# A retention phase re-planned: scores in two pairs of heads, the normalization moved from ScalarE to VectorE, no ranks in the planner

## The chip, the cores and the metric

One Trainium2 chip, one of its cores. The time is the device time of one execution in microseconds (us). The engines are TensorE (PE, matmuls; PEld is its weight loads), VectorE (DVE), ScalarE (ACT), GpSimd (POOL) and SyncE (SP, which issues the DMAs). They run side by side, each in the order of its own instructions, and wait for each other at semaphores.

## The reference

A decoder layer of three parts over x of 4 x 1024 x 512: attention, retention against a context, and a feed-forward part with fake quantization; a layer norm follows each. Only the middle part is touched. Cut to it:

```python
q, k, v = heads of query @ W_Q, key @ W_K, value @ W_V      # 16 heads of 32
q, k = _xpos(q), _xpos(k, downscale=True)                   # rotary with a scale
sim = einsum('bhnd,bhsd->bhns', q, k) * decay_mask          # gamma_h ** (n - s), causal
ret = einsum('bhns,bhsd->bhnd', sim, v)
ret = (ret - mu) / sqrt(var + 1e-5)                         # per head
gate = silu(query @ g_w.T + g_b)
out = ret * gate @ out_w.T + out_b
x = layernorm(x + out)                                      # feeds the last part
# the last part begins with: scale = sigmoid(clip) * max(abs(x)) / 127
```

## The kernel before

Three phases run one after the other with a barrier between: attention, retention (`retention_phase`, names r_...), feed-forward. In the retention phase each batch of 1024 rows is done in two halves of 512 rows, so there are 8 halves; a half has 4 units of 4 heads each (128 of the 512 features), so there are 32 units.

- Context rows come in tiles of 128. They are split into a high and a low fp16 half (`split`: ACT makes the high, DVE the low); K and V of the tile are three fp16 products each (high x high, low x high, high x low), 12 matmuls of 512 columns. They are cut into three parts of four matmuls (K.0, K.1, K), so that the planner can put other work between. K is turned with a rotary table (DVE, POOL), transposed on PE (kt) and split again; the running state S of each head is a product of K and V (S) that is masked by DVE and added by POOL.
- For each unit: Q is a product, is rotated (DVE stream shuffle and product with cos, POOL product with sin and sum), then split: ACT makes qh, DVE makes ql. The scores A are 48 matmuls on 32 rows each: for 4 chunks of 128 rows, for 3 split products, for 4 heads. A head has 32 features, so the four heads stand in four row groups of PE and write to four different PSUM banks. DVE multiplies each head's scores by the decay mask (AD, four per unit). R adds the state's share and the product with V, then the group norm (sq, var, sd, ri, rx, rt), the gate and z.
- For each half: four output tiles (out), the sum with x, bn_stats and bn_aggr on DVE, one square root on ACT (norm), and then per tile the normalization (tn), the store to DRAM, and the maximum of the absolute values (am), which the last phase needs.

PSUM has six banks for all products (`pj`), and two for R. The order of every engine is written out beforehand by a planner, `retention_plan`, with class `Flow`: it plays the phase with an assumed length for each piece of work and a condition for its start, and the order in which pieces start becomes the order of instructions. For an engine with several pieces ready, `pick` takes the one of lowest rank (the table RANK), else the first that came. The lengths and ranks are not in the program that runs; only the order is.

## Time and profile before

| | us |
|---|---|
| median of 3 runs (2022.48 to 2023.19) | 2023.17 |
| the profiled execution | 2022.48 |
| its span, first to last instruction | 2020.3 |
| PE busy over the span | 1751.9 (87%) |
| DVE, POOL, ACT busy | 1437.0, 1163.1, 1060.0 |
| retention phase (instructions of it) | about 1030 to 1650 |
| PE, DVE, ACT, POOL busy from 1035 to 1650 | 567.5, 450.7, 268.9, 391.9 |

Busy time is summed over an engine's instructions, overlaps counted once. PE matmuls are pipelined, so one that is shown with 0.38 us may have the next start 0.215 us behind it. The 2.2 us between span and time lie around the program. The clock of PE was granted in full in nearly the whole phase.

### The profile page before, as it was taken

What the parts mean: (1) busy time and instruction counts of PE and PEld (TensorE: products, weight loads), DVE (VectorE), ACT (ScalarE), POOL (GpSimd) and SP (SyncE); (2) the same over time, 40 slices, a digit from 0 to 9 for tenths busy, and PEclk for the clock granted to TensorE, in tenths of its full rate; (3) what the DMA queues carried; (4) which work ended last, traced back from release to release, by engine and by line L of the source; (5) the groups of instructions that cost most, each with busy time, mean ns of one, the idle gap of its engine ahead of it and who ended that gap; (6) DMA issues with size and microseconds to landing.
All of it is one profiled execution on the core that took longest, in us unless ns stands there. A gap on an engine that the chain in (4) does not pass through costs nothing. (4 is left out here: it accounts for less than half of the span.)

```text
span 2020.3 us, 34892 instructions
## 1 busy us (share of the span) xinstructions
PE 1751.9 (87%) x12594; PEld 823.5 (41%) x12594; DVE 1437.0 (71%) x2607; ACT 1060.0 (52%) x1845; POOL 1163.1 (58%) x1053
## 2 busy tenths in 40 slices
PE   3988999989999999996759999999999936789786
PEld 1433444334443344432225555555555512344332
DVE  4678756886578756777336777877777747777698
ACT  3346555565546555565413443454455428666695
POOL 4058877597787877597826667667667620000043
PEclk9998999999999999997779999999999967999898
DMA  5133101231112111212150211211121133241264
GB/s 187 33 106 121 35 26 54 70 98 32 44 60 74 51 28 53 68 58 86 42 182 22 64 57 45 69 64 59 48 90 40 37 131 146 100 156 42 79 242 164
DMA packets 112723, 159.71 MB, mean 79 GB/s; under 512 B 23337, under 2 KB 65833, under 8 KB 111657
## 3 DMA queue, kind: packets, MB, share of 16 engines
q1 hardware_dynamic: 107176, 148.98, 22.3%
q10 hardware_dynamic: 5376, 8.52, 1.4%
q8 instruction: 100, 1.64, 0.3%
q14 instruction: 71, 0.57, 0.1%
HBM read 98.31 MB, written 33.82 MB: 65 GB/s over the span
## 5 line engine op out<-in xcount | busy, mean ns | idle before, releaser
L1030 DVE TENSOR_REDUCE a_nm<-a_mx 128x1 f32<-128x512 f32 (+3 forms) x768 | 389.0, 549 | 162.8 <-PE a_mx L1214 131.7
L1103 POOL TENSOR_TENSOR a_P<-a_P 128x512 f32<-128x512 f32 (+3 forms) x266 | 271.6, 1051 | 121.0 <-PE a_o L1243 102.9
L861 ACT ACTIVATE a_P<-a_mx 128x512 f32<-128x512 f32 (+3 forms) x470 | 213.6, 498 | 183.2 <-PE a_mx L1231 99.1
L1228 PE MATMUL a_mx<-a_Qs,a_Ks 128*128 128x512 f16 (+3 forms) x768 | 232.7, 338 | 25.4 <-DVE a_nm L1030 12.9
L1210 PE MATMUL a_mx<-a_Ks,a_Qs 96*128 96x512 f16 (+3 forms) x768 | 235.0, 333 | 20.5 <-DVE a_nm L1030 13.3
L2478 POOL TENSOR_TENSOR f_xr<-f_xr,f_sg 128x512 f32<-128x512 f32 x32 | 46.8, 1471 | 315.5 <-DVE f_sg L2451 313.9
L1103 POOL TENSOR_TENSOR a_P<-a_P,share 128x512 f32<-128x512 f32 (+3 forms) x178 | 177.6, 1026 | 19.0 <-ACT share L861 10.2
L861 ACT ACTIVATE share<-a_mx 128x512 f32<-128x512 f32 (+3 forms) x298 | 131.1, 486 | 107.3 <-PE a_mx L1231 61.0
L1908 PE MATMUL r_pj<-share,r_cth 128*128 128x512 f16 x512 | 163.4, 382 | 17.0 <-DVE r_ctl L1731 16.1
L1908 PE MATMUL r_pj<-r_xTh,share 128*128 128x512 f16 x512 | 159.1, 379 | 4.7 <-DVE r_xTl L1768 4.4
L1228 PEld LDWEIGHTS a_mx<-a_Qs,a_Ks 128*128 128x128 f16 x768 | 73.4, 100 | 173.4 <-issue 87.4
L1243 PE MATMUL a_o<-a_P,a_V 128*32 128x512 f32 (+3 forms) x940 | 126.6, 525 | 18.5 <-ACT a_P L861 17.8
L1103 POOL TENSOR_TENSOR share<-share,a_P 128x512 f32<-128x512 f32 (+3 forms) x120 | 113.7, 972 | 12.2 <-ACT a_P L861 6.3
L1210 PEld LDWEIGHTS a_mx<-a_Ks,a_Qs 96*128 96x128 f16 x768 | 74.1, 98 | 112.4 <-DVE a_nm L1030 37.5
L1128 PE MATMUL a_mx<-share,a_wkh 128*128 128x512 f16 x256 | 82.5, 383 | 33.4 <-DVE share L902 32.1
L1214 PE MATMUL a_mx<-a_mqk,a_identb 128*128 128x128 bf16 x512 | 110.5, 222 | 0.0
L1231 PE MATMUL a_mx<-a_mkq,a_identb 128*128 128x128 bf16 x512 | 109.9, 226 | 0.0
L2531 PE MATMUL f_pj<-f_wd,f_hq 128*128 128x512 bf16 x352 | 88.3, 410 | 22.6 <-ACT f_hq L2337 22.6
L1114 POOL TENSOR_TENSOR a_Ol<-a_on,a_Oh 128x512 f16<-128x512 f32 x32 | 38.3, 1198 | 118.8 <-ACT a_Oh L878 118.6
L2513 PE MATMUL f_pj<-f_xqT,f_wg 128*128 128x512 bf16 x352 | 95.9, 397 | 11.7 <-DVE f_wu L2409 6.9
L1128 PE MATMUL a_mx<-share 128*128 128x512 f16 x384 | 99.6, 385 | 1.5 <-ACT a_tmp L838 1.4
L2513 PE MATMUL f_pj<-f_xqT,f_wu 128*128 128x512 bf16 x352 | 95.7, 397 | 4.1 <-DVE f_h L2432 4.1
(259 smaller groups left out, 4247.7 us busy)
## 6 DMA issues: line engine op xcount, KB each, us to landing
f_xr<-x_scratch SPq DMA_DIRECT2D x64, 256.0 KB, 4.0
a_stage<-in_xT SPq DMA_DIRECT2D x24, 512.0 KB, 4.2
h_scratch<-f_h SPq DMA_DIRECT2D x3, 2816.0 KB, 9.1
f_h<-h_scratch SPq DMA_DIRECT2D x3, 2816.0 KB, 9.6
a_Ks<-a_kph SPq DMA_DIRECT2D x256, 32.0 KB, 1.9
a_Qs<-a_qph SPq DMA_DIRECT2D x256, 32.0 KB, 1.9
a_xt<-in_x ACTq DMA_DIRECT2D x32, 256.0 KB, 3.3
x_scratch<-a_xt SPq DMA_DIRECT2D x32, 256.0 KB, 2.5
```

Source lines behind the costliest of these rows:

```text
L861: act.activation(Pf[pf.at[key]][:, off:512], pb[:, off:512], ACT.Exp).then_inc(p_exp, 1)
L1030: dve.tensor_reduce(nm[:, col:col + 1], bank_of(it)[:, 0:n], AXX, ALU.max).then_inc(max_dve, 1)
L1103: pool.tensor_tensor(total[:, off:512], total[:, off:512], Pf[pf.at[key]][:, off:512], ALU.add).then_inc(add_pool, 1)
L1128: m = pe.matmul(out, u, v, start=(n == 0), stop=(n == 11))
L1210: m = pe.matmul(pb[:, 0:n], Qs[s][0:96, j, qt * P:(qt + 1) * P], Ks[s][0:96, j, hf * 512:hf * 512 + n], start=True, stop=not diag)
L1214: m = pe.matmul(pb[:, n - P:n], identb[:, :], mqk[:, :], start=False, stop=True)
L1228: m = pe.matmul(pb[:, off:512], Ks[s][:, j, kt * P:(kt + 1) * P], Qs[s][:, j, qb * 512 + off:(qb + 1) * 512], start=True, stop=not diag)
L1231: m = pe.matmul(pb[:, off:off + P], identb[:, :], mkq[:, :], start=False, stop=True)
L1243: m = pe.matmul(o[32 * j:32 * j + 32, off:512], V[b % 2][:, kt, (4 * g + j) * HD:(4 * g + j + 1) * HD], Pf[pf.at[(u, qb, j, kt)]][:, off:5 ...
L1908: m = pe.matmul(out, u, v, start=(i == 0), stop=(i == 11))
L2513: m = pe.matmul(bank[pj.at[(name, *key)]][:, :], ww[:, k, i * P:(i + 1) * P], xqT[blk % 2][:, k, :], start=(k == 0), stop=(k == 3))
L2531: mm = pe.matmul(bank[pj.at[it]][:, :], hq[m % 2][:, i, k * P:(k + 1) * P], wd[:, i, :], start=(i == 0), stop=(i == IT - 1))
```

## The change

1. The scores of a unit are issued in two runs, heads 0 and 1, then heads 2 and 3, each with 24 matmuls. A run needs two free banks instead of four. `a_mm` is counted twice a unit.
2. The normalization `tn` is no longer an ACT activation with scale rs and bias -mean*rs, but a DVE tensor_scalar (y - mean) * rs. The small DVE product that made -mean*rs (`mr`) is gone. In the plan the four `tn` of a half come first, then the four maxima `am`.
3. RANK is gone, and some assumed lengths are others. The order of all engines changes with this; the orders of the two other phases stay the same.

```diff
-RANK = {("DVE", "ql"): 0, ("DVE", "Q"): 0, ("POOL", "Q"): 0, ("POOL", "Qd"): 0, ("ACT", "Q"): 0, ("DVE", "am"): 2}
...
-            put("ACT", ("split", b, t), 0.55, lambda: put("DVE", ("split", b, t), 1.0, split),
+            put("ACT", ("split", b, t), 0.55, lambda: put("DVE", ("split", b, t), 0.62, split),
...
-        heads = [("AD", *u, j) for j in range(4)]
-
-        def made():
-            done.add(("A", *u))
-            for key in heads:
-                put("DVE", key, 0.62, lambda key=key: (give(key), done.add(key)), lambda: was("R", n - 2))
-        pe_item(A, place, ("A", *u), 0.95, made, lambda: bank_ok("AD", 4) and has(
-            ("ql", *u), *(("kt", b, 4 * hf + i) for i in range(4))), lambda: [take(key) for key in heads])
+        def pair(pr):
+            heads = [("AD", *u, j) for j in (2 * pr, 2 * pr + 1)]
+
+            def made():
+                if pr:
+                    done.add(("A", *u))
+                for key in heads:
+                    put("DVE", key, 0.62, lambda key=key: (give(key), done.add(key)), lambda: was("R", n - 2))
+            pe_item(A, place + 0.1 * pr, ("A", *u, pr), 0.85, made, lambda: bank_ok("AD", 2) and has(
+                ("ql", *u), *(("kt", b, 4 * hf + i) for i in range(4))), lambda: [take(key) for key in heads])
+        pair(0)
+        pair(1)
...
         def scale():
             for i in range(4):
-                put("ACT", ("tn", b, hf, i), 0.55, lambda i=i: scaled(i))
-
-        def scaled(i):
-            put("SP", ("tn", b, hf, i), 0.5, lambda: after(1.8, lambda: stored(i)))
-            put("DVE", ("am", b, hf, i), 0.6, lambda: done.add(("am", b, hf, i)))
+                put("DVE", ("tn", b, hf, i), 0.45, lambda i=i: put("SP", ("tn", b, hf, i), 0.5, lambda: after(1.8, lambda: stored(i))))
+            for i in range(4):
+                put("DVE", ("am", b, hf, i), 0.6, lambda i=i: done.add(("am", b, hf, i)))
...
-            elif kind == "tn":
-                b, hf, k = key
-                w.wait_ge(rs_dve, 2 * num[("norm", b, hf)])
-                act.activation(yt[k][:, :], yt[k][:, :], ACT.Identity, bias=mr[:, k:k + 1], scale=rs[:, k:k + 1]
-                               ).then_inc(tn_act, 1)
...
-                if n > 1:
-                    w.wait_ge(tn_act, 4 * (n - 1))
                 dve.reciprocal(rs[:, 0:4], sd[:, 0:4]).then_inc(rs_dve, 1)
-                w.wait_ge(rs_dve, 2 * n - 1)
-                dve.scalar_tensor_tensor(mr[:, 0:4], ag[:, 0:4, 0], -1.0, rs[:, 0:4], ALU.mult, ALU.mult).then_inc(rs_dve, 1)
+            elif kind == "tn":
+                b, hf, k = key
+                w.wait_ge(rs_dve, num[("norm", b, hf)])
+                dve.tensor_scalar(yt[k][:, :], yt[k][:, :], ag[:, k, 0:1], rs[:, k:k + 1], ALU.subtract, ALU.mult
+                                  ).then_inc(tn_dve, 1)
...
-                for j in range(4):
+                heads = (2 * pr, 2 * pr + 1)
+                for j in heads:
                     w.wait_ge(*after(("AD", b, hf, g, j)))
...
-                        for j in range(4):
+                        for j in heads:
```

On PE, ahead of the fourth unit's scores of the third half: r_V,r_kdr is the product for the state, r_cth and r_ctl are the parts of K, r_xrow the transposed rows of x, r_qh and r_ql the scores. Before:

```order
L1940 MATMUL r_pj<-r_V,r_kdr 128x128 x4
L1908 MATMUL r_pj<-share,r_cth 128x512
L1908 MATMUL r_pj<-share,r_ctl 128x512
L1908 MATMUL r_pj<-share,r_cth 128x512 x2
L1908 MATMUL r_pj<-share,r_ctl 128x512
L1908 MATMUL r_pj<-share,r_cth 128x512 x2
L1908 MATMUL r_pj<-share,r_ctl 128x512
L1948 MATMUL r_pj<-r_identf,r_xrow 128x128 x4
L1968 MATMUL r_pj<-r_qh,r_kTh 128x128 x4
L1968 MATMUL r_pj<-r_ql,r_kTh 128x128 x4
L1968 MATMUL r_pj<-r_qh,r_kTl 128x128 x4
```

The same place now, where the first pair starts:

```order
L1897 MATMUL r_pj<-r_xTl,share 128x512
L1929 MATMUL r_pj<-r_V,r_kdr 128x128 x4
L1958 MATMUL r_pj<-r_qh,r_kTh 128x128 x2
L1958 MATMUL r_pj<-r_ql,r_kTh 128x128 x2
L1958 MATMUL r_pj<-r_qh,r_kTl 128x128 x2
```

The pair comes right after the state product; the K parts and the transposes moved behind it. Twelve rows of the first pair later, its end and the start of the second:

```order
L1958 MATMUL r_pj<-r_ql,r_kTh 128x128 x2
L1958 MATMUL r_pj<-r_qh,r_kTl 128x128 x2
L1897 MATMUL r_pj<-share,r_cth 128x512
L1897 MATMUL r_pj<-share,r_ctl 128x512
L1897 MATMUL r_pj<-share,r_cth 128x512 x2
L1937 MATMUL r_pj<-r_identf,r_xrow 128x128 x4
L1958 MATMUL r_pj<-r_qh,r_kTh 128x128 x2
L1958 MATMUL r_pj<-r_ql,r_kTh 128x128 x2
```

A part of K and a transpose stand between the pairs. Over the phase the order has 54 separate runs of scores where there were 32: 10 second pairs follow the first at once, 22 do not.

On DVE, after the last output tile of the half before: r_rs is the reciprocal of the deviations, r_yt the rows normalized, amax the maxima, r_sqT and r_vs the variance piece, r_ctl the low half of the context, r_kTl that of K transposed, r_kvm the state's mask, r_rex and r_xTl pieces of the group norm and of x. Before:

```order
L1835 RECIPROCAL r_rs<-r_sd 128x4
L1837 SCALAR_TENSOR_TENSOR r_mr<-r_ag,r_rs 128x4
L1842 TENSOR_REDUCE amax<-r_yt 128x1 x4
L1801 STREAM_TRANSPOSE r_sqT<-r_sq 128x512
L1805 TENSOR_REDUCE r_vs<-r_sqT 128x16
L1786 TENSOR_TENSOR r_ql<-r_q,r_qh 128x512
L1731 SCALAR_TENSOR_TENSOR r_ctl<-r_cst,r_cth 128x512
L1810 RECIPROCAL r_rv<-r_rv 128x16
L1753 TENSOR_TENSOR r_kTl<-r_pj,r_kTh 128x4x128
L1768 SCALAR_TENSOR_TENSOR r_xTl<-r_pj,r_xTh 128x4x128
L1762 TENSOR_TENSOR r_kvm<-r_pj,r_blk 128x512
```

And now:

```order
L1821 RECIPROCAL r_rs<-r_sd 128x4
L1825 TENSOR_SCALAR r_yt<-r_yt,r_ag,r_rs 128x512 x4
L1831 TENSOR_REDUCE amax<-r_yt 128x1 x4
L1789 STREAM_TRANSPOSE r_sqT<-r_sq 128x512
L1793 TENSOR_REDUCE r_vs<-r_sqT 128x16
L1719 SCALAR_TENSOR_TENSOR r_ctl<-r_cst,r_cth 128x512
L1774 TENSOR_TENSOR r_ql<-r_q,r_qh 128x512
L1741 TENSOR_TENSOR r_kTl<-r_pj,r_kTh 128x4x128
L1798 RECIPROCAL r_rv<-r_rv 128x16
L1750 TENSOR_TENSOR r_kvm<-r_pj,r_blk 128x512
L1756 SCALAR_TENSOR_TENSOR r_xTl<-r_pj,r_xTh 128x4x128
L1782 TENSOR_TENSOR r_AD<-r_pj,r_Dm 128x512 x2
```

Four pieces came in ahead of the maxima, the small product left, and the low half of the context moved ahead of the low half of Q.

## Rows read from the trace of the kernel before

**Rows 1.** Windows of the phase: length, busy us of PE, PEld, DVE, ACT, POOL; clock, DMA

```profile
1085.00:1605.00 520.00, 503.60 (x4786) 284.46 (x4785) 404.01 (x697) 240.07 (x368) 351.64 (x273) 1.00 0.17 54
1614.00:1650.00 36.00, 14.63 (x104) 6.84 (x92) 17.81 (x33) 10.50 (x16) 11.16 (x10) 0.76 0.22 74
```

**Rows 2.** waits of PE from 1080 to 1605: us in total, times, longest

```profile
PE r_pj L1968 <- DVE r_kvm L1762: 6.8, 7, 1.1
PE r_pj L1908 <- DVE r_xTl L1768: 4.4, 6, 1.3
PE r_pj L1968 <- DVE r_ql L1786: 1.5, 3, 0.5
```

**Rows 3.** timeline of PE around the scores of one unit: start us, us, engine, line

```profile
1180.53 0.38 PE L1908 MATMUL r_pj<-share,r_ctl 128*128 128x512 f16 x1
1180.75 0.59 PE L1908 MATMUL r_pj<-share,r_cth 128*128 128x512 f16 x2
1181.27 0.23 PE L1968 MATMUL r_pj<-r_qh,r_kTh 32*128 32x128 f16 x4
...
1181.90 0.22 PE L1968 MATMUL r_pj<-r_qh,r_kTl 32*128 32x128 f16 x4
1182.06 0.39 PE L1908 MATMUL r_pj<-share,r_zl 128*128 128x512 f16 x1
```

**Rows 4.** timeline of DVE at the end of one half

```profile
1263.30 0.17 DVE L1835 RECIPROCAL r_rs<-r_sd 128x4 f32<-128x4 f32 x1
...
1265.18 2.80 DVE L1842 TENSOR_REDUCE amax<-r_yt 128x1 f32<-128x512 f32 x4 [0.88 <-ACT r_yt L1721]
1267.90 0.70 DVE L1801 STREAM_TRANSPOSE r_sqT<-r_sq 128x512 f32<-128x512 f32 x1
...
1269.24 1.75 DVE L1786 TENSOR_TENSOR r_ql<-r_q,r_qh 128x512 f16<-128x512 f32 x1
1270.91 0.68 DVE L1731 SCALAR_TENSOR_TENSOR r_ctl<-r_cst,r_cth 128x512 f16<-128x512 f32 x1
1271.67 0.62 DVE L1753 TENSOR_TENSOR r_kTl<-r_pj,r_kTh 128x512 f16<-128x512 f32 x1
1272.81 0.68 DVE L1762 TENSOR_TENSOR r_kvm<-r_pj,r_blk 128x512 f32<-128x512 f32 x1
```

**Rows 5.** tensor_scalar of the other phases: by group (mean ns); by line (min/median/max)

```profile
L1079 DVE TENSOR_SCALAR a_xt<-a_xt,a_ag,a_rs 128x512 f32<-128x512 f32 x32 | 26.0, 872 | 0.2
...
L2466 DVE TENSOR_SCALAR f_xr<-f_xr,f_ag,f_rs x32: 532/536/1510, 1928.3 to 2015.7; 128x512 f32<-128x512 f32 x32
```

**Rows 6.** timeline of DVE (two bursts) and POOL (beside the second)

```profile
618.99 3.05 DVE L1079 TENSOR_SCALAR a_xt<-a_xt,a_ag,a_rs 128x512 f32<-128x512 f32 x4
...
814.51 4.11 DVE L1079 TENSOR_SCALAR a_xt<-a_xt,a_ag,a_rs 128x512 f32<-128x512 f32 x4
...
813.93 4.41 POOL L1103 TENSOR_TENSOR a_P<-a_P,share 128x384 f32<-128x384 f32 x4 [2.14 <-ACT share L861]
```

**Rows 7.** timeline of PE ahead of the fourth unit's scores

```profile
1267.41 0.60 PE L1948 MATMUL r_pj<-r_identf,r_xrow 128*128 128x128 f32 x4
1267.85 0.38 PE L1908 MATMUL r_pj<-r_xTl,share 128*128 128x512 f16 x1
...
1273.74 0.24 PE L1968 MATMUL r_pj<-r_qh,r_kTh 32*128 32x128 f16 x4 [1.04 <-DVE r_kvm L1762]
```

**Rows 8.** timeline of POOL, last Q piece of that half

```profile
1265.59 1.27 POOL L1877 TENSOR_TENSOR r_q<-r_q 128x512 f32<-128x512 f32 x1
```

**Rows 9.** timeline of DVE ahead of the last unit's scores

```profile
1609.78 0.13 DVE L1835 RECIPROCAL r_rs<-r_sd 128x4 f32<-128x4 f32 x1
...
1612.52 0.68 DVE L1786 TENSOR_TENSOR r_ql<-r_q,r_qh 128x512 f16<-128x512 f32 x1
```

**Rows 10.** timeline at the phase's end, DVE and ACT

```profile
1643.66 0.18 DVE L1835 RECIPROCAL r_rs<-r_sd 128x4 f32<-128x4 f32 x1 [0.36 <-ACT r_sd L1717]
...
1644.07 2.93 ACT L1721 ACTIVATE r_yt<-r_yt,r_mr,r_rs 128x512 f32<-128x512 f32 x4 [0.44 <-DVE r_mr L1837]
```

More of the change, by code:

```diff
@@ L155, in pick @@
     def pick(self, engine):
-        held, best = set(), None
+        held = set()
         for piece in self.ready[engine]:
@@ L160, in pick @@
             if kind not in held and (piece[3] is None or piece[3]()):
-                rank = self.rank.get((engine, kind), 1)
-                if best is None or rank < best[0]:
-                    best = (rank, piece)
+                self.ready[engine].remove(piece)
+                return piece
             held.add(kind)
-        if best:
-            self.ready[engine].remove(best[1])
-        return best and best[1]
+        return None
     def run(self, pick_pe):
@@ L1330, in k_made @@
         def k_made():
-            put("DVE", ("K", b, t), 1.5, k_out, lambda: n < 1 or has(("ktmm", n - 1), ("kd", n - 1)))
+            put("DVE", ("K", b, t), 1.85, k_out, lambda: n < 1 or has(("ktmm", n - 1), ("kd", n - 1)))
         def k_out():
@@ L1397, in made @@
         def made():
-            put("DVE", ("Q", *u), 1.4, out, lambda: was("qd", n - 1) and was("ql", n - 1))
+            put("DVE", ("Q", *u), 1.25, out, lambda: was("qd", n - 1) and was("ql", n - 1))
         def out():
             give(("Q", *u))
-            put("POOL", ("Q", *u), 2.55, turned)
+            put("POOL", ("Q", *u), 2.45, turned)
         def turned():
-            put("POOL", ("Qd", *u), 1.36, lambda: done.add(("qd", *u)), lambda: was("R", n - 2))
-            put("ACT", ("Q", *u), 0.53, lambda: put("DVE", ("ql", *u), 1.05, lambda: done.add(("ql", *u))), lambda: was("A", n - 2))
+            put("POOL", ("Qd", *u), 1.21, lambda: done.add(("qd", *u)), lambda: was("R", n - 2))
+            put("ACT", ("Q", *u), 0.53, lambda: put("DVE", ("ql", *u), 0.62, lambda: done.add(("ql", *u))), lambda: was("A", n - 2))
         product(QG, places, "Q", u, lambda: has(*(("xT", *u[:2], k) for k in range(4))), made)
@@ L1445, in rt @@
             done.add(("rt", *u))
-            put("POOL", ("zg", *u), 1.4, gated, lambda: has(("G", *u)))
+            put("POOL", ("zg", *u), 1.21, gated, lambda: has(("G", *u)))
         def gated():
@@ L1466, in landed @@
         def landed():
-            put("POOL", ("y", *key), 1.43, lambda: done.add(("y", *key)))
+            put("POOL", ("y", *key), 1.21, lambda: done.add(("y", *key)))
         def made():
             done.add(("outmm", *key))
-            put("DVE", ("out", *key), 1.5, out, lambda: has(("y", *key)))
+            put("DVE", ("out", *key), 1.75, out, lambda: has(("y", *key)))
         def out():
@@ L1476, in out @@
             if k == 3:
-                put("ACT", ("norm", b, hf), 2.8, lambda: put("DVE", ("norm", b, hf), 0.3, scale))
+                put("ACT", ("norm", b, hf), 2.8, lambda: put("DVE", ("norm", b, hf), 0.12, scale))
         def scale():
             for i in range(4):
-                put("ACT", ("tn", b, hf, i), 0.55, lambda i=i: scaled(i))
-        def scaled(i):
-            put("SP", ("tn", b, hf, i), 0.5, lambda: after(1.8, lambda: stored(i)))
-            put("DVE", ("am", b, hf, i), 0.6, lambda: done.add(("am", b, hf, i)))
+                put("DVE", ("tn", b, hf, i), 0.45, lambda i=i: put("SP", ("tn", b, hf, i), 0.5, lambda: after(1.8, lambda: stored(i))))
+            for i in range(4):
+                put("DVE", ("am", b, hf, i), 0.6, lambda i=i: done.add(("am", b, hf, i)))
         def stored(i):
@@ L1569, in retention_phase @@
     st, ag = sb("st", [P, 4, 6], F32), sb("ag", [P, 4, 2], F32)
-    sd, rs, mr = (sb(n, [P, 4], F32) for n in ("sd", "rs", "mr"))
+    sd, rs = sb("sd", [P, 4], F32), sb("rs", [P, 4], F32)
     bank, ret = ph.banks("pj", 6), ph.banks("rt", 2)
@@ L1681, in scalar @@
                 if n > 2:
[L1682 removed]
+                    w.wait_ge(a_mm, 2 * (n - 2))
                 act.activation(qh[n % 2][:, :], q1[:, :], ACT.Copy).then_inc(q_hi, 1)
@@ L1789, in vector @@
                 i = num[("R", b, hf, g)]
-                w.wait_ge(a_mm, num[("A", b, hf, g)])
+                w.wait_ge(a_mm, num[("A", b, hf, g, j // 2)])
                 w.wait_ge(const_in, NCONST)
```

13 lines of the change are left out of this document (5 added, 8 removed).

## The prediction

> **What bounds the kernel now.** Read the 40 slices and the windows first: the change touches only the retention phase, from about 1030 to 1650 us. In its even part PE is busy for 503.6 of 520 us at the full granted clock, DVE for 404 (78%), POOL for 352, ACT for 240 [rows 1]. PE sets the pace; what it idles is 16.4 us in 520. The waits say how: the scores of a unit (line 1968) wait 6.8 us in seven pieces for a bank that DVE empties late, 1.5 us for the low half of Q; queries and gates wait 4.4 us for the transposed rows [rows 2]. The last 36 us are another thing: PE is busy for 14.6, and a chain over DVE, ACT, POOL and back decides. So in the even part an added PE microsecond costs one, a DVE microsecond costs only where PE waits for it, and in the tail it is the other way round.
>
> **Scores in two pairs.** The timeline around one unit's scores shows full-array matmuls of 512 columns starting every 0.215 us (1180.53, then two from 1180.75, of which the second starts at about 1180.965), then twelve rounds of four from 1181.27, the last at 1181.90, then the next product at 1182.06 [rows 3]. A round comes every 0.0557 us, which is a quarter of 0.215 (0.054): 128 columns at one column per 0.42 ns. So the four heads of a round run beside each other, and twelve rounds cannot be shorter with two heads in each. A pair costs as much as four did: 12 x 0.0557 = 0.67 us. Around it stand 0.09 us (1181.18 would have been the next start, 1181.27 was) and 0.12 us (1181.94 to 1182.06), together 0.21 us for going into the narrow rows and out.
> There are 32 units, so 32 x 0.67 = 21.4 us of second pairs. The order shows 54 runs of scores where 32 were: 22 second pairs stand apart, with products between, and pay 22 x 0.21 = 4.6 us more; 10 follow the first at once. Sum 26.0 us, less the last unit's 0.67 + 0.21, since PE waits there anyway: **25.2 us**. Bounds: below, 0.054 a round and no switch cost is 20; above, 27. The masks (four DVE pieces a unit) keep their number, and two can start when the first pair is done.
>
> **Two free banks instead of four.** The 6.8 us are waits for a free bank. They, and the other 9.6 us, can shrink, and PE's longer work gives the others time: between 0 and -16. But the DVE burst below ends at the same place, so the 6 waits in the even part go over into the next term; of the rest I take **-5 us** (half of 9.6).
>
> **Normalization from ACT to DVE.** Once per half (8 times) DVE now does, in one row: reciprocal, four tensor_scalar, four maxima, and only then the variance piece, the low half of ctx, the low half of Q and of K transposed, which the fourth unit's scores need. Before, ACT did the four and DVE's maxima followed 1.7 us after the reciprocal [rows 4].
> What one costs on DVE: the same instruction takes 0.87 us in the mean in the attention phase beside a busy POOL, and 0.54 (median) in the last phase, where POOL is mostly idle [rows 5]. Two bursts of four show the spread: 3.05 and 4.11 us, the second beside four POOL pieces that fill 4.41 us [rows 6]. POOL is busy in the stretch in question, so I take 4 x 0.87 = 3.5 us, with 2.1 (4 x 0.53, the shortest there) and 4.1 as ends.
> At the halves of the even part, worked at the one of 1263.30 [rows 4]: reciprocal 0.17; the four 3.5; maxima 2.72 (1265.18 to 1267.90); variance 1.34 (to 1269.24); ctx 0.60 (1270.91 to 1271.51); Q low 1.67 (1269.24 to 1270.91); K low 0.55 (from 1271.67). Sum 10.55: K low is there at 1273.85, and the pair starts 0.3 later, as before after the bank (1273.41 to 1273.74), at 1274.15. PE would be there earlier than before: it now comes to the scores right after the state product, without the two K parts (8 x 0.215) and the transposes (0.44, 1267.41 to 1267.85) that stood ahead of them, so at 1273.74 - 1.04 - 2.16 = 1270.54 [rows 7]. It waits 3.6 us instead of 1.04: 2.55 a half, six halves (a seventh lies in the tail): **15.3 us**. With bursts of 2.1 it is 1.15 a half, 6.9; with 4.1 it is 3.15, 18.9. POOL is no later than DVE there: its last Q piece began at 1265.59 [rows 8]; with one more piece of that length ahead and the lock of four short DVE pieces it ends at about 1270.3, ACT's copy 0.6 later, still before 1271.6, when DVE comes to Q low.
> The Trainium skill (SBUF — State Buffer, Who interferes with whom) says that tensor_scalar in a two-port mode and a GpSimd instruction exclude each other for the whole instruction, in the order of issue. The burst of 4.11 us beside 4.41 us of POOL agrees. Taken to its end it is the fourth rival below.
>
> **The tail.** The burst of the seventh half comes before the last unit's scores. Reciprocal to Q low took 2.74 us (1609.78 to 1612.52) [rows 9]; now 0.17 + 3.5 + 2.72 + 1.34 = 7.7: +5.0 on the chain to the end. After the last products the small product mr and ACT's first piece go: ACT began 0.41 us after the reciprocal and took 2.93 for four [rows 10], DVE begins right behind it (0.2) and with POOL idle takes 2.1, so the last store leaves 1.0 us sooner: -1.0. Together **+4.0** (2.6 to 4.6).
>
> **Ranks and lengths.** The planner no longer moves Q first. In PE's order the work between Q and the scores shrinks (second unit 11.2 to 9.4 us, first 6.9 to 6.5), so the 1.5 us of waits for Q low may grow; POOL has one rotary piece fewer ahead of it in some units. I set it at 0, bounds -2 and +8 (a wait like the 1.04 in each of the eight halves). ACT has eight more table loads (62 for 54 in its order) and 32 pieces fewer: nothing waits there.
>
> **Sum.** 2022.48 (the profiled execution; its span is 2020.3, the median 0.7 higher) + 25.2 - 5 + 15.3 + 4.0 = **2062**. Its own range: low ends 20 - 10 + 6.9 + 2.6 give 2042, high ends 27 + 0 + 18.9 + 4.6 + 4 (half of the ranks' 8) give 2077.
>
> **Rivals.**
> 1. The burst is covered, and only the PE term is left. For it: DVE idles 116 of 520 us and needs 28 more. Against: it has no slack just there, where PE already waits for it. With 1 us in the tail, 25.2 - 5 + 1 gives 2044.
> 2. The banks give back: all 16 us of waits go. 25.2 - 16 + 2 gives 2034. Against: most of them are not for four banks at once.
> 3. Faster: the scores are bound by issue (0.014 us a matmul), not by columns. Then a pair costs half, the second pair only its 22 x 0.21, the 8.3 us of waits ahead of the scores (6.8 and 1.5) go, and the end gains 1: 2022.5 + 4.6 - 8.3 - 1 = 2018. It turns at a round of two under 0.035 us. Against: 512 columns never come faster than 0.215.
> 4. The lock in full: each of the four waits for a POOL piece of 1.27 [rows 8] and then runs 0.53: 7.2 a burst, 6.25 a half, 37.5 in six, 7.7 in the tail: 2022.5 + 25.2 - 5 + 37.5 + 7.7 = 2088. For it: the burst of 4.11. Against: there POOL's four pieces took no longer than DVE's four.
>
> **How the numbers follow.** Forecast 0.52, rival 1 0.25, rival 2 0.08, rival 3 0.05, rival 4 0.10. Two tenths of one per cent (4 us) is what can be told from no change. Faster 0.04 and the same 0.02 come from rivals 3 and 2, slower 0.94. The range 2041 to 2078 leaves out rivals 3 and 4 and most of 2.
>
> **What would show it.** Right: a line of scores with x1536 matmuls as before, rounds of two every 0.055 us, about 54 starts; PE busy in the phase up by 20 or more; a wait of the fourth unit's scores of 3 us or more, put down to DVE's Q low or K low, in six halves; tensor_scalar on r_yt at 0.8 to 1.0 us; the tail's Q low 4 us later after its reciprocal. Wrong: rounds of two every 0.028 us; the fourth unit's wait at 1 us; or the phase longer than the sum of both, which would say that the order of POOL and ACT, which I set at 0, costs.

## The result and the profile after

| | us |
|---|---|
| before, median of 4 runs (2022.48 to 2030.55) | 2023.18 |
| changed kernel, median of 4 runs (2085.08 to 2113.91) | 2091.72 |
| ratio, with its 95% interval | 1.035 (1.0268 to 1.0432) |
| forecast and range | 2062 (2041 to 2078) |
| the profiled execution of the changed kernel, its span | 2096.15, 2094.3 |

The direction was right, the size was not: 68.5 us slower where I said 39, and outside the range. In a second set of runs (below) the ratio was 1.030.

Where the time is. The phases are cut by the first product of retention (before 1035.41, now 1048.77) and by the first instruction of the last phase (1650.34, now 1724.41).

| us | before | changed | difference |
|---|---|---|---|
| attention | 1035.4 | 1048.8 | +13.4 |
| retention | 614.9 | 675.6 | +60.7 |
| feed-forward | 369.9 | 369.9 | 0.0 |

The 13.4 us of attention, whose instructions are the same, were not there in a repeat, which had 1035.6. So the question is retention, +60.7 against a forecast of +39.5. I cut it once more, with PE's own columns: its time from the first scores to the last unit's scores is split into idle time (the gaps the trace shows) and the rest, here "working".

| us | before | changed | difference | forecast |
|---|---|---|---|---|
| to the first scores | 50.5 | 49.6 | -0.9 | 0 |
| working | 510.1 | 553.8 | +43.7 | +25.2 |
| idle | 16.4 | 30.7 | +14.3 | -5 + 15.3 |
| wait of the last unit's scores | 1.0 | 6.5 | +5.5 | +5.0 |
| from there to the phase's end | 37.0 | 35.1 | -1.9 | -1.0 |

Four of the five lines are within about 4 us of the forecast. The fifth, PE's working time, is 18.5 us too long, although PE has the same matmuls.

The windows of the changed kernel's trace, columns as in [rows 1]: the even part, the end, and then the stretch around one of the six long waits:

```profile
1098.00:1618.00 520.00, 492.77 (x4288) 283.66 (x4286) 387.53 (x645) 212.78 (x318) 325.51 (x250) 0.96 0.15 49
1690.00:1724.00 34.00, 16.46 (x128) 8.93 (x124) 17.59 (x33) 3.72 (x7) 9.68 (x8) 0.75 0.09 35
...
1216.00:1220.00 4.00, 0.25 (x4) 0.09 (x5) 3.97 (x8) 1.34 (x3) 1.25 (x2) 0.88 0.36 107
1220.00:1228.00 8.00, 8.00 (x65) 5.17 (x66) 6.10 (x11) 2.54 (x4) 2.53 (x2) 0.50 0.25 68
1228.00:1236.00 8.00, 8.00 (x68) 4.55 (x67) 4.56 (x9) 3.90 (x6) 3.71 (x3) 0.92 0.01 4
1236.00:1298.00 62.00, 60.81 (x516) 34.30 (x515) 46.05 (x75) 24.36 (x37) 44.24 (x34) 1.00 0.15 52
```

The third last number is the granted clock of PE: 0.96 in the even part, where [rows 1] had 1.00. Cut finer, it falls near the end of the stretch in which PE stands idle (0.88 over 1216 to 1220), is 0.50 (the lower of the two levels, 1.2 GHz) for all of the next 8 us, and 1.00 again from 1236 on. PE is busy without a gap in those 8 us, so to an idle count they look like good work.

The waits of PE from 1093 to 1618, as in [rows 2]:

```profile
PE r_pj L1958 <- DVE r_ql L1774: 20.4, 9, 4.0
PE r_pj L1958 <- DVE r_kTl L1741: 3.4, 6, 0.6
PE r_pj L1897 <- DVE r_kvm L1750: 1.1, 4, 0.3
```

The wait for a bank behind r_kvm is gone; the scores now wait for Q's low half, which the trace shows in six halves with 3.75, 3.97, 3.75, 3.96, 3.74 and 3.37 us, 22.5 in all.

PE's timeline at the first of them, where [rows 7] had 1.04 us:

```profile
1215.16 1.05 PE L1929 MATMUL r_pj<-r_V,r_kdr 128*128 128x128 f32 x8
1219.96 0.29 PE L1958 MATMUL r_pj<-r_qh,r_kTh 32*128 32x128 f16 x2 [3.75 <-DVE r_ql L1774]
1220.02 0.34 PE L1958 MATMUL r_pj<-r_ql,r_kTh 32*128 32x128 f16 x2
1220.12 0.34 PE L1958 MATMUL r_pj<-r_qh,r_kTl 32*128 32x128 f16 x2
...
1221.35 0.61 PE L1897 MATMUL r_pj<-share,r_cth 128*128 128x512 f16 x1
1221.75 0.63 PE L1897 MATMUL r_pj<-share,r_ctl 128*128 128x512 f16 x1
```

A round of two heads starts 0.10 to 0.11 us after the one before, not 0.0557 as in [rows 3], and a product 0.40 after the one before, not 0.215. It is the same work at half the clock.

DVE and POOL over the same stretch, the places of [rows 4] and [rows 8]; then the line of the four normalizations over the whole phase (min/median/max in ns):

```profile
1209.54 0.17 DVE L1821 RECIPROCAL r_rs<-r_sd 128x4 f32<-128x4 f32 x1
1209.74 5.16 DVE L1825 TENSOR_SCALAR r_yt<-r_yt,r_ag,r_rs 128x512 f32<-128x512 f32 x4
1214.82 2.45 DVE L1831 TENSOR_REDUCE amax<-r_yt 128x1 f32<-128x512 f32 x4
1217.20 0.69 DVE L1789 STREAM_TRANSPOSE r_sqT<-r_sq 128x512 f32<-128x512 f32 x1
...
1218.53 0.68 DVE L1719 SCALAR_TENSOR_TENSOR r_ctl<-r_cst,r_cth 128x512 f16<-128x512 f32 x1
1219.13 0.68 DVE L1774 TENSOR_TENSOR r_ql<-r_q,r_qh 128x512 f16<-128x512 f32 x1
...
1210.45 1.34 POOL L1883 TENSOR_TENSOR r_zl<-r_zt,r_zh 128x512 f16<-128x512 f32 x1
1211.75 1.44 POOL L1863 TENSOR_TENSOR r_q<-r_shf,r_sinQ 128x512 f32<-128x512 f32 x1
1213.27 1.34 POOL L1866 TENSOR_TENSOR r_q<-r_q 128x512 f32<-128x512 f32 x1
1214.69 1.34 POOL L1872 TENSOR_TENSOR r_qdec<-r_q,r_qd 128x512 f32<-128x512 f32 x1
...
L1825 DVE TENSOR_SCALAR r_yt<-r_yt,r_ag,r_rs x32: 539/1374/1498, 1209.7 to 1720.0; 128x512 f32<-128x512 f32 x32
```

The burst took 5.16 us, 1.29 a piece, with POOL's pieces beginning 1.3 to 1.5 us apart beside it. I had 0.87 a piece. Q's low half in turn took 0.68, not the 1.67 that I had from [rows 4].

The end, where [rows 9] and [rows 10] stood, in the timelines of DVE and of PE:

```profile
1680.14 0.17 DVE L1821 RECIPROCAL r_rs<-r_sd 128x4 f32<-128x4 f32 x1
1680.34 4.65 DVE L1825 TENSOR_SCALAR r_yt<-r_yt,r_ag,r_rs 128x512 f32<-128x512 f32 x4
...
1688.63 0.68 DVE L1774 TENSOR_TENSOR r_ql<-r_q,r_qh 128x512 f16<-128x512 f32 x1
1689.36 0.29 PE L1958 MATMUL r_pj<-r_qh,r_kTh 32*128 32x128 f16 x2 [6.49 <-DVE r_ql L1774]
...
1718.39 0.18 DVE L1821 RECIPROCAL r_rs<-r_sd 128x4 f32<-128x4 f32 x1 [0.36 <-ACT r_sd L1710]
1718.60 1.92 DVE L1825 TENSOR_SCALAR r_yt<-r_yt,r_ag,r_rs 128x512 f32<-128x512 f32 x4
```

From the reciprocal to Q's low half it is 8.49 us (2.74 before, 7.7 forecast). The last burst, with POOL idle, took 1.92 for four (forecast 2.1).

### The profile page after: what moved, and what is told of

The parts are those of the page before. It is cut to its first block and busy times, and to the rows that moved or that the text cites. A ratio compares the mean times of both kernels' runs of the same rounds, so it can differ in the third digit from the quotient of the medians.

```text
span 2094.3 us, 34864 instructions
## 1 busy us (share of the span) xinstructions
PE 1794.2 (86%) x12568; PEld 855.2 (41%) x12594; DVE 1478.1 (71%) x2631; ACT 1048.6 (50%) x1821; POOL 1170.7 (56%) x1053
## 5 line engine op out<-in xcount | busy, mean ns | idle before, releaser
L1206 PE MATMUL a_mx<-a_Ks,a_Qs 96*128 96x512 f16 (+3 forms) x768 | 235.0, 333 | 32.2 <-DVE a_nm L1026 21.3
L1099 POOL TENSOR_TENSOR a_P<-a_P,share 128x512 f32<-128x512 f32 (+3 forms) x178 | 176.0, 1017 | 23.2 <-ACT share L857 14.6
L1897 PE MATMUL r_pj<-share,r_cth 128*128 128x512 f16 x512 | 170.6, 399 | 18.2 <-DVE r_ctl L1719 16.5
L1124 PE MATMUL a_mx<-share,a_wkh 128*128 128x512 f16 x256 | 83.2, 386 | 33.3 <-DVE share L898 32.2
L1689 ACT ACTIVATE r_sq<-r_rt 128x512 f32<-128x512 f32 x32 | 19.1, 597 | 167.3 <-PE r_rt L1979 167.3
L1897 PE MATMUL r_pj<-share,r_ctl 128*128 128x512 f16 x256 | 102.3, 400 | 0.0
```

What stands on the lines that cost most here:

```text
L1099: pool.tensor_tensor(total[:, off:512], total[:, off:512], Pf[pf.at[key]][:, off:512], ALU.add).then_inc(add_pool, 1)
L1206: m = pe.matmul(pb[:, 0:n], Qs[s][0:96, j, qt * P:(qt + 1) * P], Ks[s][0:96, j, hf * 512:hf * 512 + n], start=True, stop=not diag)
L1897: m = pe.matmul(out, u, v, start=(i == 0), stop=(i == 11))
```

## The experiments

The executions of one kernel, before included, differed by up to 40 us in these runs. In the profiled executions nearly all of the difference lies in the attention phase, which took 1031.9 to 1068.2 us with the same instructions; what does it is shown further down ("The changed kernel again"). The retention phase of the changed kernel took 675.6 and 676.1 us in its two. So I compare retention phases, one profiled execution of each kernel, and give the ratio of the whole times where there were enough runs. The theory at the start: pairs cost what the forecast says, the burst makes the waits, and each long wait also costs clock. The rivals: pairs cost more than their columns, or the new order does.

All profiles together, cut as above. "Clock" is the working time beyond that of the same matmuls at the full clock: 510.1 with four heads at once (before), 533.3 with pairs (the runs of pairs without a burst, 533.3 and 533.5), 24.1 more for the added matmuls of the first filled kernel.

| retention, us | whole | working | idle | last unit's wait | clock |
|---|---|---|---|---|---|
| before | 614.9 | 510.1 | 16.4 | 1.0 | 0 |
| order alone | 614.7 | 509.1 | 14.1 | 5.1 | 0 |
| pairs alone | 637.8 | 533.5 | 14.5 | 1.8 | 0 |
| pairs, order | 635.5 | 533.3 | 13.5 | 3.0 | 0 |
| burst alone | 637.4 | 519.6 | 27.8 | 3.1 | 9.5 |
| burst, order | 648.3 | 519.1 | 34.6 | 8.2 | 9.0 |
| burst, pairs | 657.4 | 544.0 | 22.3 | 4.1 | 10.7 |
| all three (changed) | 675.6 | 553.8 | 30.7 | 6.5 | 20.5 |
| changed, PE filled in the waits | 658.7 | 558.5 | 10.6 | 3.0 | 1.1 |
| changed, accumulating form | 648.9 | 538.0 | 19.5 | 4.8 | 4.7 |
| changed, burst held | 658.9 | 537.9 | 32.2 | 0.6 | 4.6 |
| before with burst, held | 637.3 | 517.3 | 30.7 | 1.0 | 7.2 |
| before, PE filled at the end | 612.4 | 510.0 | 16.4 | 1.0 | 0 |

### Pairs alone

```diff
-        pe_item(A, place, ("A", *u), 0.95, made, ...)
+        pair(0)
+        pair(1)
```

> The kernel before with one part of the change alone: scores in two pairs of heads; the normalization stays on ScalarE, ranks and assumed lengths stay. My theory (the extra 30 us over the forecast come from TensorE's clock, which falls after each 3.8 us wait for the burst of four normalizations): here there is no burst, so only the pair term is left, +25.2 - 5, that is 2043 us (2038 to 2050), granted clock 1.00 in the even part, no wait over 1.5 us. Rival A (the pairs themselves cost more than 0.67 us each, or break up the order): 2055 or more, with the clock at 1.00. Rival B (the narrow rounds of two lower the clock by themselves): the clock below 0.98 in the even part here too.

Retention 637.8 (+22.9); ratio of the whole times 1.009 (1.0049 to 1.0131). The median of the whole times, 2068.9, is above the 2055 of rival A, but before itself had 2044.54 in those runs, not 2023. From its windows, 520 us of the even part:

```profile
1116.00:1636.00 520.00, 505.51 (x4575) 291.67 (x4572) 389.89 (x670) 245.43 (x367) 343.87 (x265) 1.00 0.17 54
```

PE is busy for 505.5 of 520 us at a clock of 1.00. Its working time grew by 23.4, where the forecast had 25.2: the columns of the second pairs and the way in and out, and nothing else. Rivals A and B fall. The five microseconds that the free banks were to give back did not come: idle time is 14.5 against 16.4.

### Burst alone

```diff
-                put("ACT", ("tn", b, hf, i), 0.55, lambda i=i: scaled(i))
+                put("DVE", ("tn", b, hf, i), 0.45, ...)
```

> The kernel before with one part alone: the normalization on VectorE, four pieces in a row behind the reciprocal; scores in one run of four heads, ranks and assumed lengths stay (so two of the maxima fall behind Q's low half). My theory: a burst of about 5.2 us lengthens the stretch from the reciprocal to the fourth unit's scores by some 2.3 us, the wait there goes from 1.0 to about 3.3 us in six halves (+14), the granted clock falls to about 0.5 for some 8 us behind each (+4 each, +24), tail +4: about 2064 us (2052 to 2075), clock about 0.96 in the even part. Rival A (the wait costs only itself): 2040, clock 1.00. Rival C (VectorE's slack covers it in this order, and the wait stays near 1 us): 2024 to 2028.

Retention 637.4 (+22.5), ratio 1.0109 (1.0073 to 1.0145); I had expected 41 us. DVE's burst, and PE's wait in front of the fourth unit's scores:

```profile
1202.61 5.16 DVE L1830 TENSOR_SCALAR r_yt<-r_yt,r_ag,r_rs 128x512 f32<-128x512 f32 x4
...
1214.24 0.24 PE L1962 MATMUL r_pj<-r_qh,r_kTh 32*128 32x128 f16 x4 [3.83 <-DVE r_kvm L1755]
```

The burst is 5.16 us long again, and the waits are 3.8 to 3.9 us in six halves, here for the bank behind r_kvm (the trace puts the sixth down to another bank). The clock is lower than 1.00 between first and last scores (0.978), and costs 9.5 us, half of what it costs in the changed kernel. So waits of the same length do not cost the same clock.

### Order alone, and with pairs

```diff
-    flow.rank = RANK
...
-            put("DVE", ("K", b, t), 1.5, ...
+            put("DVE", ("K", b, t), 1.85, ...
```

> The kernel before with one part alone: no ranks in the planner and the new assumed lengths, so only the order of instructions changes. My theory: no difference, 2019 to 2028 us, clock 1.00. Rival D (the 30 us that the forecast lacks come from the order, which I had set at 0): 2040 or more, with new waits of PE for Q's low half or of R for the masks.

> The kernel before with pairs and with the order without ranks, the normalization left on ScalarE: the last of the eight combinations. Theory: the order costs only where the burst of normalizations stands in it too (+11 us with four heads at once, +18 with pairs), because then four maxima more stand between the burst and Q's low half; without the burst it costs nothing: retention 635 to 641 us, as with the pairs alone (637.8). Rival (pairs and order together make part of it without a burst): 645 or more.

Retention 614.7 (-0.2; ratio 1.0006, 0.9968 to 1.0043) and 635.5 (2.3 less than pairs alone). Without the burst the order costs nothing in sum, with or without pairs. It does shift waits: alone, it makes the last unit's scores wait 5.1 us instead of 1.0, and the rest of the phase is shorter by as much.

### The other two combinations

> The changed kernel with the scores in one run of four heads again (burst of normalizations and the order without ranks as in the changed kernel). In retention time the parts alone gave +22.9 (pairs), +22.5 (normalization on VectorE), -0.2 (order); together they gave +61, so 15 to 16 us belong to no part alone. Theory (the clock falls for longer where, with pairs, only 24 narrow matmuls stand between the long wait and the next stop): without pairs the wait is again 3.8 us but the clock behind it is granted low for no longer than with the burst alone (clock 0.978 between first and last scores), retention 635 to 641. Rival (the order without ranks makes the interaction, since then the four maxima too stand ahead of the scores): clock 0.96 or less, retention 648 to 655.

> The kernel before with both parts of code, pairs and normalization on VectorE, but ranks and assumed lengths kept: so two of the four maxima stand behind Q's low half. If pairs and burst together make the interaction of 15 us: retention 672 to 680 as in the changed kernel. If the order without ranks is needed for it: 658 to 664 (614.9 + 22.9 + 22.5 = 660.3), with waits of 2.5 us instead of 3.8 and a clock of 0.97 to 0.98.

Burst and order with four heads at once: 648.3, which is what the rival said for the time (648 to 655), but its clock was 0.978, which is what the theory said. So of the first expectation each reading was half right. The 10.9 us over the burst alone are idle time (34.6 + 8.2 against 27.8 + 3.1, with 1 us less in the other stretches), not clock. And they do not come from longer waits ahead of the fourth unit's scores: these are 3.3 to 3.8 us, 21.5 in all, against 23.1 with the burst alone. The last unit's scores wait 5.1 us more (4.1 more with the order alone), and small waits of at most 1.2 us elsewhere make up 8.4 more.

Burst and pairs with the ranks kept: 657.4, a little under the sum of the two parts (660.3), so the order without ranks is needed for the 15 us that no part gives alone. Five of its six waits are 1.92 us and the sixth 2.18, half as long as in the changed kernel: with RANK two of the four maxima stay behind Q's low half. They are also half as long as with the burst alone (3.8): DVE's order is the same there, with two of the maxima behind Q's low half, but a pair needs only two free banks and starts when Q's low half is there. That is the gain of the free banks that the forecast looked for elsewhere.

So with pairs the order doubles the six waits (11.8 us in all to 22.5), and in the changed kernel, with waits of 3.4 to 4.0 us in front of pairs, the clock costs twice as much as in the other combinations (20.5 against 9 to 10.7). Why twice, the runs do not show.

### PE filled in the waits

```diff
+                if g == 3 and pr == 0 and (b or hf):
+                    for d in range(16):
+                        pe.matmul(bank[pj.at[("AD", b, hf, g, 0)]][:, :], Wh["WQ"][:, d % 4, 0:P], Wh["WK"][:, d % 4, :],
+                                  start=True, stop=True, skip_group_check=True)
                 w.wait_ge(q_lo, i)
```

> The changed kernel plus work that is of no use: ahead of the fourth unit's first pair, while PE would wait for Q's low half, 16 matmuls of 128x512 (16 x 0.215 = 3.44 us) into the bank that the scores then overwrite; in seven of the eight halves. Nothing else changes. My theory (the wait itself cannot be saved, but the clock behind it is lost because PE stands idle): the remaining wait is about 0.3 us, the granted clock stays at 1.00 in the 10 us behind it where it was 0.50, and each half gets 3.5 to 4.5 us shorter: 21 to 30 us less than the changed kernel in the same rounds (about 2064 to 2070). Rival A (the wait costs only itself, the 30 us come from elsewhere): same as the changed kernel or 1 to 3 us slower, 2090 to 2095.

This is the test of the clock: PE does 24.1 us of work more, and nobody reads it. Retention 658.7 instead of 675.6, 16.9 less; I had expected 21 to 30 less, and the clock gave back 19.4. (The whole times, 2086.49 against 2044.54 of before in these runs, are 1.017 in ratio, 1.0121 to 1.0221, against 1.035 of the changed kernel.) PE's timeline at the same half as above, and the even part's window:

```profile
1222.10 3.62 PE L1953 MATMUL r_pj<-share 128*128 128x512 f16 x16
1225.92 0.23 PE L1962 MATMUL r_pj<-r_qh,r_kTh 32*128 32x128 f16 x2 [0.21 <-DVE r_ql L1774]
1225.99 0.22 PE L1962 MATMUL r_pj<-r_ql,r_kTh 32*128 32x128 f16 x2
...
1226.70 0.39 PE L1897 MATMUL r_pj<-share,r_cth 128*128 128x512 f16 x1
1226.92 0.38 PE L1897 MATMUL r_pj<-share,r_ctl 128*128 128x512 f16 x1
...
1103.00:1623.00 520.00, 509.49 (x4486) 289.80 (x4485) 399.32 (x666) 219.21 (x328) 335.07 (x256) 1.00 0.16 52
```

The scores still come when Q's low half comes; but the rounds behind are 0.055 us apart again, the products 0.215, and the clock is 1.00. The term "clock" falls from 20.5 to 1.1 us. That PE stood idle ahead of them is thereby shown to be what lowered it: VectorE and GpSimd did the same as in the changed kernel, with bursts of 5.15 to 5.16 us in the six halves.

### The changed kernel again

> The changed kernel once more, unaltered, for two questions. (1) Is the retention phase's 675.6 us (60.7 more than before) the same in another execution? My theory: yes, 673 to 678, with the six waits of 3.4 to 4.0 us and a granted clock of 0.95 to 0.96 between the first and the last scores. (2) The 13 us that the attention phase was longer, with the same instructions: four other kernels with unchanged attention took 1047.7 to 1068.2 us to the first product of retention, so I take it for a difference between executions; theory: here too it lies between 1035 and 1070, and the whole time between 2085 and 2125 us. Rival: it belongs to the changed kernel, and stands at 1048 to 1050 again.

Retention 676.1, with the same waits to 0.02 us. Attention 1035.6: the 13 us of the first profile are gone. In the first profile one DVE instruction stood out; beside it the last of GpSimd's pieces there:

```profile
879.28 9.62 DVE L1017 TENSOR_TENSOR a_kpl<-a_tmp,a_kph 128x512 f16<-128x512 f32 x1
887.89 0.46 POOL L1099 TENSOR_TENSOR a_P<-a_P,share 128x128 f32<-128x128 f32 x1
```

The granted clock was 0.74 from 880 to 900 us in the first execution, and 1.00 in the second, where the instruction took 1.46 us, as in the kernel before. It is no single event. The 16 profiled executions hold 13 such instructions, all of this line of the attention phase, of 9.6 to 10.3 us, and their number goes with the length of the attention phase: with none it took 1031.9 to 1039.0 us, with one 1047.5 to 1051.3, with two 1053.9, with three 1065.8 and 1068.2. In each of the 13, GpSimd worked without a pause from the instruction's start, and the instruction ended 0.55 us after the last of GpSimd's pieces (here 888.90 and 888.35). That it stood waiting for GpSimd is the plain reading; no run tests it, and why it happens in some executions only is open. This is the spread of the whole times, and it has nothing to do with the change.

The whole time was 2083.33 and 2098.17 in the two runs of this set, ratio 1.030 (1.0185 to 1.0413). The first of them, the profiled one, has no such instruction, and lies 60.9 us above the profiled execution of before: the retention phase is the whole of the change.

### The accumulating form

```diff
-                dve.tensor_scalar(yt[k][:, :], yt[k][:, :], ag[:, k, 0:1], rs[:, k:k + 1], ALU.subtract, ALU.mult
-                                  ).then_inc(tn_dve, 1)
+                dve.tensor_scalar(yt[k][:, :], yt[k][:, :], ag[:, k, 0:1], rs[:, k:k + 1], ALU.subtract, ALU.mult,
+                                  accum_out=jk[:, k:k + 1]).then_inc(tn_dve, 1)
```

> The changed kernel with one thing other: each of the four normalizations also writes a running result to a column that nobody reads. By the Trainium skill (SBUF — State Buffer, Who interferes with whom) the form of tensor_scalar that writes its accumulator does not enter the two-port mode, so it would not wait for GpSimd. If the 1.3 us of a piece in the burst is that lock: one takes 0.6 to 0.75 us though the engine itself is slower without the mode (0.53 with it and GpSimd idle), the burst 2.6 to 3.0 instead of 5.2, the wait of the scores 1.2 to 1.6 instead of 3.8, the clock behind it stays near 1.00, retention 641 to 650 us instead of 675.6. If the lock is not the reason: pieces of 1.2 us or more and 673 to 680.

This form also changes the output (relative error 0.023), so it is a measurement of time only. Two of the four pieces and the waits of PE:

```profile
1196.98 0.81 DVE L1826 TENSOR_SCALAR_CACHE_REDUCE r_yt<-r_yt,r_ag,r_rs 128x512 f32<-128x512 f32 x1
1197.71 0.08 DVE L1826 DVE_READ_ACCUMULATOR r_yt<-r_yt,r_ag,r_rs 128x1 f32 x1
1197.71 0.80 DVE L1826 TENSOR_SCALAR_CACHE_REDUCE r_yt<-r_yt,r_ag,r_rs 128x512 f32<-128x512 f32 x1
...
PE r_pj L1959 <- DVE r_ql L1775: 12.8, 12, 2.1
```

A piece takes 0.80 (0.800 to 0.807 over all 32), whatever POOL does, and starts 0.73 after the one before; from start to start the burst is 2.91 us instead of 5.08. The six waits are 1.5 to 2.1 us, and retention is 648.9, 26.7 less than in the changed kernel, of which by the table 15.8 are clock (20.5 - 4.7), 11.2 idle time and 1.7 the last unit's wait; first and last stretch are 1.9 longer together. The retention time and the burst lie in what I had expected, the piece (0.60 to 0.75 expected) and the waits (1.2 to 1.6) are longer. So an instruction that is slower by itself (0.80 against 0.54) makes the kernel 27 us faster. The 1.29 us are made of waiting for GpSimd. That is the rule of the Trainium skill (SBUF — State Buffer, Who interferes with whom): a tensor_scalar in its two-port mode and a GpSimd instruction exclude each other, the form that writes its accumulator does not enter the mode. The trace agrees on both points: 1.29 us a piece beside GpSimd against 0.54 with it idle, and 0.80 in the accumulating form beside a busy GpSimd and an idle one alike.

### The burst held back

```diff
-                put("DVE", ("tn", b, hf, i), 0.45, ...)
+                put("DVE", ("tn", b, hf, i), 0.45, ...,
+                    lambda: h_ == 7 or has(("AD", *unit(4 * h_ + 7), 3)))
```

(the maxima likewise)

> The changed kernel with one thing other: the four normalizations and four maxima of a half are held in the plan until the masks of the fourth unit's scores are done (the last half stays as it is). VectorE has the same work. My theory (it is the place of the burst, not its amount): no wait of PE over 1.5 us in the even part, clock 1.00, retention 630 to 641 us, about what the pairs alone gave (637.8) or a little less. Rival (VectorE is short of time as a whole, or the burst only moves the wait to the next unit's Q): waits of 2 us or more for Q or K behind the burst, retention over 650.

> A candidate to beat both: the kernel before (scores in one run of four heads, ranks and lengths kept), the normalization on VectorE, and normalizations and maxima held until the fourth unit's masks are done. My theory: the seven waits of 6.8 us that the kernel before has for a bank behind its maxima go as well, and the end is 0.7 shorter: retention 606 to 612 us where before had 614.9; whole time 3 to 9 us under before in the same rounds, which may be too little to tell from the spread of the executions. Rival: the 9 us of burst make the next unit's Q and K late: 615 to 622.

The rival of the changed kernel was right, in its wait and in its time. With four heads the rival had the mechanism, but its 615 to 622 us was far too low. Timeline of DVE in the changed kernel with the burst held, and what PE waited for behind it:

```profile
1206.52 1.91 DVE L1828 TENSOR_SCALAR r_yt<-r_yt,r_ag,r_rs 128x512 f32<-128x512 f32 x4
1208.34 2.46 DVE L1834 TENSOR_REDUCE amax<-r_yt 128x1 f32<-128x512 f32 x4
...
1214.51 0.68 DVE L1759 SCALAR_TENSOR_TENSOR r_xTl<-r_pj,r_xTh 128x512 f16<-128x512 f32 x1
1215.25 0.60 PE L1900 MATMUL r_pj<-r_xTh,share 128*128 128x512 f16 x2 [2.82 <-DVE r_xTl L1759]
```

With POOL idle the four pieces take 1.91 us: no lock at all. But now the transposed rows of x, which the next half's first Q needs, are late: waits of 2.5 to 3.1 us in six halves, 17.1 in all. Retention 658.9, better than the changed kernel by 16.7, most of it clock (4.6 against 20.5); the idle time did not fall (32.2 against 30.7). With four heads at once it is 637.3, the same as the burst where the plan had put it, ratio 1.0106 (1.0068 to 1.0144). DVE idles a quarter of the even part in the first of these kernels, but not there.

### Candidates under both kernels

```diff
-            put("DVE", ("am", b, hf, i), 0.6, lambda: done.add(("am", b, hf, i)))
+            put("DVE", ("am", b, hf, i), 0.6, lambda: done.add(("am", b, hf, i)), lambda: h_ == 7 or has(
+                ("AD", *unit(31), 3) if h_ == 6 else (("AD", *unit(4 * h_ + 7), 3), ("rt", *unit(4 * h_ + 7)),
+                ("AD", *unit(4 * h_ + 8), 3), ("var_", *unit(4 * h_ + 8)))[i]))
```

> A candidate under the kernel before: before, with the four maxima of a half no longer in one piece behind the normalization but one at a time, behind the fourth unit's masks and later. Theory: the waits for the bank behind the burst of maxima (6.8 us) go and nothing comes in their place: retention 607 to 611 us (before 614.9). Rival (as in the two runs with a held burst, the next thing in the row is late instead): waits for the transposed rows rise from 4.4 by as much, 613 to 618.

Spreading the maxima of the kernel before: retention 615.0, ratio 1.0021 (0.9977 to 1.0064). The waits behind r_kvm rose from 6.8 to 9.7 and those for the rows fell from 4.4 to 0.9. The rival had the time, but the trade went the other way than it said. Five of these waits for a bank are now 1.80 to 1.90 us, and the clock stays at 1.00 over all of them.

> The same, plus work of no use for TensorE where it stands idle at the phase's ends: 10 matmuls of 128x512 ahead of the first product, 16 ahead of the first transpose (it idles 6.3 us there), 44 ahead of the last half's first output tile (it idles 10.8 us). Theory: the clock is granted in full for the products behind them, where the kernel before had 0.54 to 0.84: 2 us at the start and 1.7 at the end less, retention 603 to 608; the whole 6 to 12 us under before. Rival (the ends are set by other engines' chains and the matmuls of no use delay the start): the same as the spread alone or 1 to 3 us more.

With PE filled at both ends besides: 623.7, against 603 to 608 expected, and a ratio of the whole times of 1.0014 (0.9979 to 1.0048). The first scores came 58.1 us after the phase's first matmul instead of 50.4. Of these 7.7, 4.6 are the ten added matmuls ahead, from which the phase is now counted; the rest is lost behind the sixteen others. Another 3.4 us went between the first and the last scores, where the same five waits of 1.8 us now had two stretches at the lower clock behind them. But the last stretch fell from 36.9 to 34.7. So only the end was kept, on the kernel before:

```diff
+            for d in range(44 if it == ("out.0", 3, 1, 0) else 0):
+                pe.matmul(pb[:, :], Wh["WQ"][:, d % 4, 0:P], Wh["WK"][:, d % 4, :], start=True, stop=True,
+                          skip_group_check=True)
```

> A candidate under the kernel before: before, with 44 matmuls of 128x512 of no use ahead of the last half's first output tile, where TensorE idles 10.8 us. In the last run with such work at both ends, the time from the last scores to the phase's end went from 36.9 to 34.7 us. Theory: here too, retention 612 to 613.5 (before 614.9), which the whole times cannot tell from their spread. Rival (the gain came from elsewhere in that run): 614.5 to 616.

Retention 612.4. PE at the end, where the kernel before idled 10.81 us and then had its products 0.43 us apart:

```profile
1621.33 9.67 PE L1921 MATMUL r_pj<-share 128*128 128x512 f16 x44
1632.15 0.39 PE L1908 MATMUL r_pj<-share,r_zh 128*128 128x512 f16 x1 [1.15 <-POOL r_zl L1894]
1632.38 0.38 PE L1908 MATMUL r_pj<-share,r_zl 128*128 128x512 f16 x1
1632.59 0.59 PE L1908 MATMUL r_pj<-share,r_zh 128*128 128x512 f16 x2
```

The products are 0.215 us apart from the start. The ratio of the whole times is 0.9982 (0.9972 to 0.9991): 44 matmuls that nobody reads make the kernel before 0.2% faster, so this version is under both kernels. The gain is of the size of the 2.5 us in the retention phase.

## Why the prediction was wrong, by its own steps

**Scores in two pairs: right.** 25.2 forecast, 23.4 and 23.2 measured in the two kernels with pairs and no burst. The rounds of two are 0.055 us apart, the trace has 54 runs of scores, and the number of matmuls is the same. Rival 3 falls.

**Free banks: a little too much.** Idle time other than the six waits was 16.4 - 6 x 1.04 = 10.2 and is 30.7 - 22.5 = 8.2: 2 us less, not 5. Rival 2 falls.

**The burst's wait: right in sum, by errors that cancel, which is luck.** The stretch from the reciprocal to the fourth unit's scores was worked out as 10.55 + 0.3 us and took 10.42 (1209.54 to 1219.96). From start to start the burst was 5.08, not 3.5 (+1.6), since I took the attention phase's mean (0.87) for a place where POOL never pauses. Q's low half was 0.68, not 1.67 (-1.0), K's low half was not needed first (-0.55), and the maxima took 2.38, not 2.72 (-0.3). PE came to the scores 6.7 us after the reciprocal, where I had 7.2, which gave back the 0.4 that the stretch was shorter. The wait was 3.76 in the mean (3.6 forecast), six of them +16.3 (15.3). Rival 4 had the mechanism of the long pieces, but its burst of 7.2 was too long, its 6.25 us more a half were 2.7, and that its 2088 is near the measured time is chance: it had no clock. Rival 1 falls.

**The tail: right.** The last unit's scores wait 5.5 us more (5.0 forecast), the end is 1.9 shorter (1.0 forecast).

**Ranks and lengths: right without the burst.** -0.2 us alone, -2.3 with pairs. With the burst they cost 18 us in the kernel with pairs: 10.7 in the six waits, because all four maxima stand ahead of Q's low half, 9.8 of clock, 2.4 ahead of the last unit, less 2.3 in other idle time and 2.3 at the two ends. The longer waits were in the chain of 10.55 already, read from the order as it now is, so they are no missing term; the clock behind them is. With four heads at once they cost 11, by other and smaller waits.

**The step that failed: the sum itself.** It adds microseconds of waiting to microseconds of work at the full clock. At or behind the end of each of the six long waits the clock was granted at 0.50, for 3.4 to 10.2 us, and the work in these stretches took twice as long: 20.5 us in all, 3.4 a half in the mean, which no term had. With it the sum is 39.5 + 20.5 = 60, against the 60.7 measured. The fill run takes 19.4 of the 20.5 away and leaves DVE as it was. The warning stood in the rows I showed: in [rows 1] the last 36 us have a clock of 0.76 with PE busy for 14.6 of them, while the even part, whose waits were at most 1.3 us [rows 2], had 1.00. I wrote that PE runs there "at the full granted clock" and did not ask what would become of that with waits of 3.6. For the range the same holds: its high end had no clock, either. And with 4 us as what can be told from no change I had the noise too small by far: whole times of one kernel differed by up to 40 us.

The measured median lies 8 us above what retention gives (2023.2 + 60.7 = 2083.9). The 9.6 us instructions of the attention phase cover that: the one profiled execution of the changed kernel without them had 2083.33.

What stays open: what decides whether the clock falls behind a wait, and how long it stays low. It is not the length of the wait alone. In the changed kernel a wait of 3.75 us was followed by 10.2 us at 0.50 in one half and another of 3.75 by 3.4 us, and the second execution has the same pattern. In the kernel with burst and order and four heads at once, the first of six such waits lowered nothing. Six waits of 1.9 to 2.2 us cost 10.7 us of clock in one kernel, six of 1.5 to 2.1 cost 4.7 in another, and five of 1.8 cost nothing in a third. I have no rule for that.

## What to carry to other kernels

Where TensorE sets the pace at the full clock, price a new wait of some microseconds at more than its length: look in the profile for a stretch in which TensorE had idled as long, and read the granted clock behind it. In these kernels that gives a range and not a figure: the six waits of 3.3 to 4.0 us ahead of the fourth unit's scores cost 9 to 20 us of clock. Before moving work to VectorE, look at what GpSimd does in just that stretch, and take the duration from such a stretch; a form that is slower by itself can be the faster one there. And a share of idle time over a phase does not say that there is room at any one place: the burst made the scores late in one place and the next half's rows in the other. Where executions of one kernel differ by more than the effect, compare the one phase that changed, and look for single instructions that are many times their usual length.

## What the runs showed of the hardware that I had not expected

- Six waits of 3.4 to 4.0 us in 590 us of an otherwise busy TensorE cost 20.5 us of clock on top of their 22.5 us; with useless matmuls in them, 1.1.
- tensor_scalar of 128x512 in fp32 took 0.54 us with GpSimd idle, 1.29 in the mean of a burst of four beside GpSimd, and 0.80 at all times in the accumulating form.
- One VectorE tensor_tensor of 128x512, otherwise 0.8 to 1.5 us in those places, took 9.6 to 10.3 us in 13 cases in 16 executions, each time until 0.55 us after an unbroken row of GpSimd pieces had ended. The attention phase, the same in all kernels, took 1031.9 to 1068.2 us with their number, while the retention phase of the changed kernel repeated to 0.5.
